# The last five units of an attention and MLP kernel: closing slots replaced by one written-out order per engine

### What is the reference?

```python
def block(x):                                  # (1, 96, 512, 512) float32
    x = x + conv_attention(ln_c(x))
    t = to_tokens(x)
    t = t + ffn(ln_t(t))
    return from_tokens(t, x)

def conv_attention(x):                         # per window of 8x8 pixels
    qkv = depthwise3x3(einsum('oi,bihw->bohw', qkv_w, windows(x)) + qkv_b) + dw_b
    q, k, v = to_heads(split(qkv))             # (window, head, 16, 64)
    q, k = q * hd ** -0.5 / norm(q), k / norm(k)
    attn_ch = softmax(einsum('bhcn,bhdn->bhcd', q, k) * temperature)
    attn_sp = softmax(einsum('bhcn,bhcm->bhnm', q, k) + bias)
    out = einsum('bhcd,bhdn->bhcn', attn_ch, v)
    out = einsum('bhcn,bhnm->bhcm', out, attn_sp)
    return einsum('oi,bihw->bohw', proj_w, out) + proj_b

def ffn(x):                                    # 96 -> 384 -> 96
    h = relu(q_acc(q_acc(q_mul(x) @ q_mul(W1).T) + q_mul(b1)))
    return q_acc(q_acc(q_mul(h) @ q_mul(W2).T) + q_mul(b2))
# q_mul rounds to e5m2, q_acc to e5m10
```

### What does the change do?

The loops over the closing slots are replaced, on every engine, by one written-out list of the last five units' steps. Banks are passed to the steps as arguments, so that a step takes another bank than in the slots (`weigh_late_v` writes `turn_ps`, late transpositions of q, k and v go to `conv_ps`). `x1_pix_late` and `x1_late` are two more buffers, for the last three and the last two units. The last unit's row sums of exponentials, and its hidden layer from matmul to output matmul, go in thirds, each waited for by itself. The slots before them' lists stay as they are. Every operation on the last units is still done; the sums and the hidden layer's bias, copies and bits of the last unit are three smaller instructions in place of one. In the diff helpers that only gained a bank argument are left out.

```diff
@@ -153,6 +153,8 @@
         hq = sb("hq", [128, MT, PX], FP8)
         f16 = sb("f16", [C, PX], FP16)
         fb16 = sb("fb16", [C, PX], FP16)
+        x1_late = sb("x1_late", [C, 2, PX])
+        x1_pix_late = sb("x1_pix_late", [128, 2, NQ, C])
         o_sb = sb("o_sb", [C, OB, PX])
@@ -194,6 +196,14 @@
         def live(unit):
             return 0 <= unit < N
+        def x1_pix_of(m):
+            return x1_pix_late[:, m % 2, :, :] if m >= N - 3 else x1_pix[:, :, :]
+        def x1_of(m):
+            return x1_late[:, m % 2, :] if m >= N - 2 else x1[:, m % 2, :]
         LAG = 5
         def after_set(eng, name, u):
@@ -232,8 +242,8 @@
         def unpaired(ap):
             return ap.rearrange("p (i n h) -> p i h n", n=NP, h=2)
-        def both_heads():
-            return wide_ps[0:C, 0:2, :].rearrange("p h (i a n) -> p (h i) a n", a=2, n=NP)
+        def both_heads(pair):
+            return pair[0:C, 0:2, :].rearrange("p h (i a n) -> p (h i) a n", a=2, n=NP)
         def by_half(ap):
             return ap.rearrange("p (i h n) -> p i h n", n=NP, h=2)
@@ -245,14 +255,10 @@
         SLOTS = range(-5, N - 3)
-        LAST_SLOTS = range(N - 3, N + 2)
+        LAST = range(N - 5, N)
         def units(t):
             return t + 5, t + 4, t + 3, t + 2, t + 1, t, t - 1, t - 2
-        def last_units(t):
-            return units(t)[3:]
         FILLS = 5
         PREPS = 6
@@ -338,16 +344,13 @@
                     sp.dma_start(out[g - 1], o_sb[:, (g - 1) % OB, :]).then_inc(s_o[(g - 1) % OB], 16)
                 if a >= 0:
                     load_pix(a + XB)
-            for t in LAST_SLOTS:
-                n, s, m, g, f = last_units(t)
-                if live(n):
-                    gather_v(n)
-                    part_heads(n)
-                load_chan(m + CB)
-                if live(g - 1):
-                    after(sp, "out", g - 1)
-                    sp.dma_start(out[g - 1], o_sb[:, (g - 1) % OB, :]).then_inc(s_o[(g - 1) % OB], 16)
+            e, d, c, b, a = LAST
+            gather_v(a)
+            part_heads(a)
+            load_chan(a)
+            for u in LAST:
+                after(sp, "out", u)
+                sp.dma_start(out[u], o_sb[:, u % OB, :]).then_inc(s_o[u % OB], 16)
             for b in range(OB):
                 sp.wait_ge(s_o[b], 16 * (N // OB))
...
@@ -412,10 +415,10 @@
                 nc.scalar.activation(p_sp[:, s % 2, r, :, :, :].rearrange("p w a n -> p (w a n)"), wide_ps[:, r, :],
                                      ACT.Exp).then_inc(done["p_sp"], 1)
-            def weighted_v(m):
+            def weighted_v(m, pair=wide_ps):
                 after(act, "ups", m)
-                nc.scalar.activation(per_window(u_sb), both_heads()[:, :, 0, :], ACT.Copy, scale=row_parity[:, 0:1])\
+                nc.scalar.activation(per_window(u_sb), both_heads(pair)[:, :, 0, :], ACT.Copy, scale=row_parity[:, 0:1])\
                    .then_inc(done["u0"], 1)
             def guess_norms(n):
...
@@ -471,11 +477,31 @@
                 nc.scalar.activation(hq[:, :, :], hb16[:, :, :], ACT.Copy, saturate=False)\
                   .then_inc(done["hq"], 1)
-            def attended_pixels(m):
+            def attended_pixels(m, bank=conv_ps[2]):
                 after(act, "xT2", m)
-                nc.scalar.activation(x1_pix[:, :, :].rearrange("p j c -> p (j c)"), conv_ps[2][:, 0:NQ * C],
+                nc.scalar.activation(x1_pix_of(m).rearrange("p j c -> p (j c)"), bank[:, 0:NQ * C],
                                      ACT.Copy).then_inc(done["xs2"], 1)
+            def late_squares(a):
+                after(act, "cvb", a)
+                square(a, 1, "ksq", "kss")
+                evacuate(a, 1, kv_sb, "kv")
+            def last_sums(g):
+                for j in range(MT):
+                    act.wait_ge(done["hps"], g + 1 + j)
+                    nc.scalar.activation(h16[:, j, :], wide_ps[:, j, :], ACT.Copy).then_inc(done["h16"], 1)
+            def last_bits(g):
+                after(act, "fps", g - 1)
+                for j in range(MT):
+                    act.wait_ge(done["hb16"], g * MT + j + 1)
+                    nc.scalar.activation(hq[:, j, :], hb16[:, j, :], ACT.Copy, saturate=False)\
+                      .then_inc(done["hq"], 1)
             def network_sums(g, bank):
...
@@ -532,39 +559,48 @@
                     hidden_bits(g)
                 if b > 0 and (live(b) or live(m)):
                     guess(b)
-            for t in LAST_SLOTS:
-                n, s, m, g, f = last_units(t)
-                if live(n):
-                    after(act, "cvb", n)
-                    evacuate(n, 1, kv_sb, "kv")
-                    square(n, 1, "ksq", "kss")
-                    normalise(g)
-                if live(m):
-                    weighted_v(m)
-                if live(f):
-                    network_sums(f, conv_ps[0])
-                if live(n):
-                    guess_norms(n)
-                if live(m):
-                    attended(m)
-                if live(s):
-                    spatial_exps(s)
-                if live(n):
-                    turned_qk(n)
-                if live(s):
-                    channel_exp(s)
-                if live(g):
-                    eight_bits(g, 1)
-                if live(m):
-                    attended_pixels(m)
-                if live(g):
-                    hidden_sums(g)
-                if live(m):
-                    guess(m + LAG)
-                if live(g):
-                    hidden_bits(g)
-                if live(m):
-                    normalise(m)
+            e, d, c, b, a = LAST
+            late_squares(a)
+            spatial_exps(b)
+            guess_norms(a)
+            network_sums(e, conv_ps[0])
+            weighted_v(c, turn_ps)
+            turned_q(a, conv_ps[0])
+            turned_k(a, conv_ps[1])
+            attended(c, (turn_ps[:, 0, :], turn_ps[:, 1, :]))
+            channel_exp(b)
+            normalise(d)
+            weighted_v(b, turn_ps)
+            attended_pixels(c, conv_ps[1])
+            spatial_exps(a)
+            attended(b, (turn_ps[:, 0, :], turn_ps[:, 1, :]))
+            eight_bits(d, conv_ps[2])
+            channel_exp(a)
+            guess(c + LAG)
+            hidden_sums(d)
+            normalise(c)
+            attended_pixels(b, conv_ps[1])
+            weighted_v(a, turn_ps)
+            eight_bits(c, conv_ps[0])
+            hidden_bits(d)
+            attended(a, (conv_ps[1], conv_ps[2]))
+            guess(b + LAG)
+            hidden_sums(c)
+            normalise(b)
+            network_sums(d, turn_ps[:, 1, :])
+            attended_pixels(a, conv_ps[0])
+            eight_bits(b, conv_ps[1])
+            hidden_bits(c)
+            guess(a + LAG)
+            hidden_sums(b)
+            normalise(a)
+            network_sums(c, turn_ps[:, 0, :])
+            eight_bits(a, conv_ps[0])
+            hidden_bits(b)
+            last_sums(a)
+            last_bits(a)
+            network_sums(b, turn_ps[:, 1, :])
+            network_sums(a, conv_ps[0])
         @block.vector
         def _(dve):
...
@@ -797,12 +833,13 @@
                                         rz_ch[:, :].unsqueeze(2).to_broadcast([C, NW, PC]),
                                         ALU.mult).then_inc(done["a_ch"], 1)
-            def add_input(m):
+            def add_input(m, bank=conv_ps[2]):
                 after(dve, "yps", m)
                 dve.wait_ge(s_xc[m % CB], 16 * (m // CB + 1))
-                after(dve, "out", m - 2)
-                nc.vector.scalar_tensor_tensor(x1[:, m % 2, :], conv_ps[2][0:C, :], proj_bias,
+                if m < N - 2:
+                    after(dve, "out", m - 2)
+                nc.vector.scalar_tensor_tensor(x1_of(m), bank[0:C, :], proj_bias,
                                                xc[:, m % CB, :], ALU.add, ALU.add).then_inc(done["x1"], 1)
             def hidden_bias(g):
...
-            def divide_v(s):
+                statistics(2, m, lambda j: x1_pix_of(m)[:, j, :])
+            def spatial_sums_of(s, r):
+                dve.wait_ge(done["pb"], s * PAIRS + r + 1)
+                nc.vector.tensor_reduce(z_sp[:, r, :, :].rearrange("p w a -> p (w a)"),
+                                        p_sp[:, s % 2, r, :, :, :].rearrange("p w a n -> p (w a) n"), AX.X, ALU.add)\
+                  .then_inc(done["z_sp"], 1)
+            def last_spatial_inverse(s):
+                dve.wait_ge(done["z_sp"], s + PAIRS)
+                nc.vector.reciprocal(rz_sp[:, :, :, :], z_sp[:, :, :, :].rearrange("p r w a -> p w r a"))\
+                  .then_inc(done["rz_sp"], 1)
+            def divide_v(s, bank=turn_ps[:, 0, :]):
                 after(dve, "rz_sp", s)
                 after(dve, "vps", s)
                 nc.vector.tensor_tensor(
                     vn[:, :, :].rearrange("p w (h d) -> p (w h) d", d=HD),
-                    turn_ps[:, 0, 0:NQ * C].rearrange("p (h d) -> p h d", d=HD),
```

(259 more changed lines are left out.)

28 lines of the change are left out of this document (14 added, 14 removed).

### What did one profiled run look like?

The page is one execution under the profiler, slowest core; times in us unless marked ns, Lnnn a source line. Parts: engine busy times, 40 slices in busy tenths (PEclk is TensorE's granted clock), DMA queues, the critical chain, the costliest instruction groups (busy, mean ns, idle before and its releaser), DMA issues.

```text
span 1204.6 us, 59471 instructions; the slowest of 8 cores (1195.2 to 1204.6 us)
## 1 busy us (share of the span) xinstructions
PE 1107.6 (92%) x22534; PEld 728.7 (60%) x22534; DVE 919.8 (76%) x3020; ACT 897.1 (74%) x1808; POOL 423.8 (35%) x521
## 2 busy tenths in 40 slices
PE   1899999999999999999999999999999999999654
PEld 0566666666666666666666666666666666666431
DVE  5378887888788877887887777888788878887551
ACT  1358878887888787878888868887888788878544
POOL 2133433333333333333434333343334333433311
PEclk9999999999999999999999989999999999999755
DMA  5132233223322332233223223222322332222100
GB/s 147 43 84 50 74 72 75 57 73 74 76 55 73 74 76 55 73 75 74 54 74 76 67 53 78 67 60 73 76 60 69 73 76 58 72 61 62 37 22 20
DMA packets 127163, 80.39 MB, mean 67 GB/s; under 512 B 87265, under 2 KB 110017, under 8 KB 126785
## 3 DMA queue, kind: packets, MB, share of 16 engines
q1 hardware_dynamic: 125746, 75.63, 26.2%
q10 hardware_dynamic: 1136, 0.96, 0.3%
HBM read 27.29 MB, written 12.58 MB: 33 GB/s over the span
## 4 chain that ended last, share of the span: by engine, by line
PE 83%; ACT 6%; issue 5%; SPq 2%; DVE 2%; DMA 2%; POOL 0%; ACTq 0%; POOLq 0%; DVEq 0%
PE conv_ps L1037 17%; PE conv_ps L1038 17%; PE wide_ps L1083 6%; PE conv_ps L1040 6%; PE conv_ps L1061 6%; PE wide_ps L1097 5%; PE turn_ps L1068 5%; PE wide_ps L1163 4%; ACT p_sp L412 4%; PE wide_ps L1192 3%; PE turn_ps L1111 3%; PE conv_ps L1138 3%; PE conv_ps L1074 2%; PE conv_ps L1068 2%; PE conv_ps L1152 2%
## 5 line engine op out<-in xcount | busy, mean ns | idle before, releaser
L1037 PE MATMUL conv_ps<-xa,conv_a 128*128 128x448 f16 (+2 forms) x1152 | 399.1, 346 | 1.9 <-DVE xb L639 1.4
L1038 PE MATMUL conv_ps<-xb,conv_b 128*128 128x448 f16 (+2 forms) x1152 | 397.9, 345 | 0.0
L980 POOL TENSOR_TENSOR p_sp<-p_sp,rel_exp 128x512 f32<-128x512 f32 x192 | 238.8, 1270 | 235.9 <-ACT p_sp L412 235.9
L969 POOL TENSOR_SCALAR xn<-xp,ln_r,ln_nb 128x96 f32<-128x96 f32 x256 | 107.6, 435 | 348.8 <-DVE ln_nb L633 348.8
L1037 PEld LDWEIGHTS conv_ps<-xa,conv_a 128*128 128x128 f16 x1152 | 112.3, 97 | 94.5 <-issue 3.2
L1038 PEld LDWEIGHTS conv_ps<-xb,conv_b 128*128 128x128 f16 x1152 | 112.9, 98 | 86.9 <-issue 1.8
L989 POOL TENSOR_TENSOR o_sb<-x,fb 96x512 f32<-96x512 f32 x64 | 73.9, 1155 | 192.2 <-DVE fb L859 192.2
L371 ACT ACTIVATE xn<-x_pix,ln_nb,ln_r 128x96 fp8e5<-128x96 f32 x256 | 98.5, 455 | 43.8 <-DVE ln_nb L633 43.8
L471 ACT ACTIVATE hq<-hb 128x1536 fp8e5<-128x1536 f16 x64 | 94.9, 1483 | 37.1 <-DVE hb L812 37.1
L818 DVE TENSOR_REDUCE z_sp<-p_sp 128x24 f32<-128x1536 f32 x64 | 112.2, 1753 | 3.7 <-POOL p_sp L980 2.5
L412 ACT ACTIVATE p_sp<-wide_ps 128x512 f32<-128x512 f32 x192 | 100.9, 598 | 10.1 <-PE wide_ps L1083 6.5
(11 more groups left out here) (116 smaller groups left out, 2338.1 us busy)
## 6 DMA issues: line engine op xcount, KB each, us to landing
xp<-x_pix SPq DMA_DIRECT2D x64, 192.0 KB, 3.6
kx<-kn SPq DMA_DIRECT2D x384, 32.0 KB, 2.0
xc<-x_chan SPq DMA_DIRECT2D x64, 192.0 KB, 3.0
out<-o_sb SPq DMA_DIRECT2D x64, 192.0 KB, 2.6
v_sb<-qv_sb SPq DMA_DIRECT2D x64, 64.0 KB, 2.6
v_sb<-v_sb SPq DMA_DIRECT2D x256, 16.0 KB, 2.2
v_sb<-kv_sb SPq DMA_DIRECT2D x64, 64.0 KB, 2.8
xr<-xa SPq DMA_DIRECT2D x128, 28.0 KB, 1.9
```

The lines of the kernel that those rows point to most:

```text
L969: nc.gpsimd.tensor_scalar(xn[0][:, j, :], xp[:, u % XB, j, :], ln_r[:, 0, j:j + 1], ln_nb[:, 0, j:j + 1], ALU.mult, ALU.add).then_inc(done ...
L980: nc.gpsimd.tensor_tensor(weights, weights, table.unsqueeze(1).to_broadcast([128, NW // 2, 2 * NP]), ALU.mult).then_inc(done["pb"], 1)
L1037: mm(dst, conv_a[:, dy + 1, cols(dx)], shifted(xa), start=(k == 0), stop=False)
L1038: mm(dst, conv_b[:, dy + 1, cols(dx)], shifted(xb), start=False, stop=False)
```

### How long did it take before?

| what | value |
|---|---|
| median of 3 runs | 1203.39 us (1201.87 to 1207.49) |
| profiled execution, slowest core (span) | 1204.6 us |
| spans of the 8 cores | 1195.2 to 1204.6 us |
| PE busy | 1107.6 us, 92% |
| DVE busy | 919.8 us, 76% |
| ACT busy | 897.1 us, 74% |
| POOL busy | 423.8 us, 35% |
| PE busy, last four of 40 slices, in tenths | 9, 6, 5, 4 |
| granted TensorE clock, the same slices, in tenths | 9, 7, 5, 5 |

### What was expected?

The prediction took dependence alone to bound the closing part: 17.4 us from earlier scores plus 6.6 behind them make 24, so 1203.4 - 24 = 1179.4, plus 1.6 for stalls gives 1181 us, range 1173 to 1189.

### Did it help?

The kernel now needs 2.3% less time.

The changed kernel takes 1176.95 us (median of 4 runs, 1174.38 to 1179.49) against 1202.87 us (1201.87 to 1207.49) for the kernel before: a ratio of 0.9773, with a 95% interval of 0.9747 to 0.98.

What follows compares the result with a forecast made beforehand.

Steps and rivals of the forecast that it cites:

- Dependence bounds it, not work: Closing part after the convolutions: 79.1 us long, though PE works 39.9, ACT 34.5 and DVE 32.7 us; only dependence bounds it.
- the floor of about 40 us: Stretch from the convolutions' end to the kernel's end: the change removes no work, so it can't go below about 40 us.
- The norms come about 3 us earlier: Last unit's key norms: written right behind the previous unit's exponentials, they come about 3 us earlier, keys moved near 1138.
- The last unit's scores start 17.4 us earlier: Last unit's spatial scores on PE: start from about 1142 instead of 1159.42, 17.4 us earlier.
- Behind the scores 6.6 us less: From the last unit's spatial scores to the end: about 38.6 us instead of 45.2, 6.6 less, ACT nearly full.
- 1.6 us for stalls where two orders meet badly: Closing part: 1.6 us added to 1179.4 us for stalls between written orders, giving 1181 us.
- The counter case: One misplaced wait holds the last unit's scores as now: about 1202 us; chance of a time within 0.5%: 0.03.

### Why was the prediction right, and where it was not?

**The main cause.** The closing part of the kernel was never short of engine time; it was a chain that crossed engines, and each engine's fixed list held its next link behind work of other units. With the lists written out, the last unit's spatial scores start 12.5 us instead of 30.6 us after the sum of its key squares, and the kernel ends 24.8 us sooner after that sum (51.0 against 75.7 us, means of eight cores). From PE's last convolution matmul, which no list has moved, it ends 23.8 us sooner (55.1 against 78.9), of a measured difference of 25.9 us between the medians. Runs that put one part back size the parts, measured from that matmul: the spatial scores of the last two units back behind the other unit's channel weighting cost 8.0 us (5.7 for the last but one, 2.3 for the last); one earlier unit's MLP back ahead of the weighting of v costs 6.1 us; the old accumulator banks for the weighting of v and the channel scores cost 3.1 us; whole steps instead of thirds 1.6 us. In sum 18.8 of 23.8 us. The remaining 5 us, in which the other units' MLP steps, the earlier norms and the clock must share, weren't isolated, and whether the parts add up exactly wasn't tried outside the two scores.

**"Dependence bounds it, not work": right.** From the convolutions' end to the kernel's end nearly the same work (ACT 34.5 us busy before and 34.6 after, DVE 32.7 and 32.7) takes 79.1 us before and 54.5 after. The same matmuls take PE 39.9 us before and 32.2 after, since part of them now run at the higher granted clock. So the floor of about 40 us that the prediction named was PE's time at the lower clock, and not fixed. The 54.5 us are still 20 us above the busiest engine's time.

**"The norms come about 3 us earlier": half of that, and not what counted.** From the sum to the logarithm it takes 1.7 us instead of 4.1 (means of eight cores). But the sum itself starts 1.0 us later after the last convolution matmul, so that the norms come 1.4 us earlier. When POOL's multiplication stands elsewhere, that 1.0 us is gone. And the keys are all moved at 1132.4, 9.1 us after the sum, and the scores start at 1135.4, with PE busy until then: in the changed kernel, too, they wait for their turn on PE, not for the keys.

**"The last unit's scores start 17.4 us earlier": right, 18.1 from the sum and 17.1 from the last convolution matmul.** The prediction gave as the reason that PE's slot holds them behind the unit before. That is about half of it. With the scores of both units back in PE's old order they still start 21.1 us after the sum and not 30.6. The other half lies in the lists of ACT and DVE as well, which the prediction didn't name ahead of the scores: one earlier unit's MLP ahead of the weighting of v, on ACT, PE and DVE, is worth 6.0 us of the scores' start by itself, measured by putting it back into the changed kernel.

**"Behind the scores 6.6 us less": right, 6.7, with one wrong reason.** It took ACT to be nearly full there. Over the 38.2 us ACT is busy 26.6, 70%. Only the middle is full: 6.96 of 8 us and 7.75 of 8 us in the two stretches from 1148 to 1164.

```profile
1148.00:1156.00 8.00, 6.42 (x66) 3.87 (x66) 4.61 (x20) 6.96 (x14) 0.03 (x1) 0.55 0.01 2
1156.00:1164.00 8.00, 3.83 (x15) 1.32 (x16) 3.02 (x17) 7.75 (x14) 2.27 (x2) 0.87 0.08 25
1164.00:1173.60 9.60, 2.72 (x6) 0.66 (x4) 1.76 (x5) 3.61 (x7) 2.29 (x2) 0.50 0.21 61
```

(Changed kernel, core 1; duration of the stretch, then busy time of PE, its weight loads, DVE, ACT and POOL, the granted clock, DMA share and GB/s.)

**"1.6 us for stalls where two orders meet badly": not needed.** The forecast without it was 1179.4 us; measured were 1176.95, inside the range of 1173 to 1189. That the two halves came out within 1 us (17.4 against 18.1, 6.6 against 6.7) is in part luck. The prediction walked through the lists with most durations at the low clock, and in the changed kernel PE's last spatial scores took 1.12 us and not 2.04, as the clock had come up; and small DVE operations beside POOL's work took 1.18 and 0.83 us instead of 0.16 and 0.17. So its terms had errors of both signs. The forecast also has no term for the 2 us that lie ahead of the closing part.

**The counter case** was that one misplaced wait would hold the last unit's scores as before. No such wait was there. But the runs show how near it is: one step of PE's list moved back by a few places (the last but one unit's scores, with ACT's exponentials of them) gave back 5.7 us from the last convolution matmul, about a quarter.

### What carries over to other kernels?

When the last tiles of a software pipeline drain, look whether the steady order is still the right one. Here it wasn't: nothing new arrives to hide the chain, so steps that finished units still owe belong behind the steps on the chain of the last unit, on every engine's list. Find the chain by what stands between two of its links on each engine, and look at its banks: with the MLP deferred and the norms' logarithm first in the old slots and banks the gain was 5.2 us of 24.8, and the weighting of v there still waited 2.07 us for an MLP result to leave its bank. And check a landmark against a second one: the sum of key squares alone made the last but one unit's scores worth 6.7 us, and the last convolution matmul makes them 5.7.

### What did the runs show of the hardware?

The granted clock fell and came back up in the closing part of both kernels. Before, on the profiled core, it did so once, early, and stayed at 0.50 over the last 67 us. Busy times of the kernel before on core 3 (stretch and its length, then PE, its weight loads, DVE, ACT, POOL, the granted clock, DMA share, GB/s):

```profile
1130.00:1132.00 2.00, 2.00 (x32) 0.87 (x17) 0.44 (x1) 0.68 (x1) 0.00 (x0) 0.50 0.19 49
1132.00:1134.00 2.00, 0.83 (x49) 0.51 (x48) 0.82 (x3) 0.91 (x3) 0.00 (x0) 0.98 0.00 0
1134.00:1136.00 2.00, 0.00 (x0) 0.00 (x0) 1.81 (x5) 0.00 (x0) 0.00 (x0) 0.88 0.00 0
1136.00:1138.00 2.00, 0.63 (x37) 0.66 (x42) 1.88 (x3) 0.00 (x0) 1.15 (x1) 0.50 0.12 17
1138.00:1204.60 66.60, 35.37 (x445) 21.00 (x429) 24.15 (x77) 30.15 (x55) 12.21 (x10) 0.50 0.08 22
```

In the changed kernel it came back for longer, and on some cores, 0 and 1 among them, once more near 1155 us. Busy times of the changed kernel on core 0, same columns:

```profile
1124.00:1128.00 4.00, 2.09 (x32) 1.64 (x37) 3.69 (x10) 1.94 (x5) 1.15 (x1) 0.50 0.03 8
1128.00:1132.00 4.00, 4.00 (x103) 2.77 (x93) 3.38 (x7) 2.60 (x8) 0.00 (x0) 0.50 0.34 48
1132.00:1136.00 4.00, 3.69 (x117) 2.98 (x117) 2.86 (x8) 1.89 (x5) 0.00 (x0) 0.82 0.38 104
1136.00:1140.00 4.00, 2.29 (x55) 1.27 (x47) 3.10 (x13) 3.11 (x9) 3.73 (x3) 1.00 0.01 4
1140.00:1144.00 4.00, 1.05 (x10) 0.81 (x16) 3.51 (x11) 2.85 (x6) 0.00 (x0) 0.53 0.00 0
```

PE was busy for the whole of the second stretch, at the lower of its two levels (0.50, 1.2 GHz), and got the higher one (1.00, 2.4 GHz) after it; when it thinned out it fell back. The Trainium skill, "TensorE: Matmul & The Clock Gate", Part 1 (The HAM clock gate), says that the default state is the throttled one and that activity releases it; the trace agrees. What it is worth here can be read from the cores. In one execution of one program their mean granted clock over the closing stretch was 0.65 on core 1 and 0.53 on cores 3 and 5, and the stretch took 50.3, 51.5 and 51.7 us. About 1.3 us of 51 go with a fifth more clock: this chain across engines gains little from a faster PE. Over the same stretch the kernel before had 0.50 to 0.54 and the changed one 0.53 to 0.65 (0.59 in the mean), so by this slope some 0.7 us of the gain would be the clock's, an estimate.

A small DVE operation takes longer beside POOL's work on the exponentials. Ahead of the sum it took 0.16 us in the kernel before and 1.18 us in the changed one, where POOL had started 0.11 us earlier, and the clamp of the squares behind the sum 0.17 and 0.83 us. With the last but one unit's scores put back, and POOL's work with them, both took 0.16 and 0.17 us again, on all eight cores. What the two engines share isn't shown by these runs.

With the changed orders but the old banks for the weighting of v and the channel scores, PE's scores of the last unit waited 1.21 us until DVE had read the other unit's weighted v from the same banks: a wait on a place, not on a value. The Trainium skill, "PSUM — Partial Sum Buffer", section "PSUM bank collisions raise a hardware error", says that two engines must be kept apart by bank and quadrant and not by address. No run here lets two engines meet in a bank, so that the chip enforces it isn't shown.
